# A graph layer and a routed feed-forward layer: two sets of SBUF buffers change places

**Trace summary.** How to read it: one execution, slowest core, us unless ns; L and a number is a source line. 1 busy time by engine, 2 the same in 40 slices (tenths; PEclk the granted TensorE clock), 3 DMA queues, 4 the chain that set the end, 5 groups by cost and what they waited for, 6 DMA issues and landing times.

```text
span 982.2 us, 14769 instructions
## 1 busy us (share of the span) xinstructions
PE 973.2 (99%) x5499; PEld 859.9 (88%) x5499; DVE 553.2 (56%) x1049; ACT 373.3 (38%) x600; POOL 387.6 (39%) x408
## 2 busy tenths in 40 slices
PE   9999999999999999999999999999999999999998
PEld 5888788788998888898989999898989998888888
DVE  6867666676557553454455445454555455555555
ACT  6743443434343433333333333333333343333332
POOL 1124334344307067707071634537071608523330
PEclk9999999999999999999999999999999999999999
DMA  9687877977631144332433535262433311322221
GB/s 336 197 241 236 267 240 233 273 236 231 208 113 65 33 140 160 115 65 65 91 119 71 168 82 185 71 184 90 92 92 72 107 37 45 92 65 65 65 63 41
DMA packets 109240, 131.36 MB, mean 134 GB/s; under 512 B 66320, under 2 KB 83984, under 8 KB 109168
## 3 DMA queue, kind: packets, MB, share of 16 engines
q1 hardware_dynamic: 98752, 99.60, 35.8%
q0 software_dynamic: 10416, 30.81, 8.8%
HBM read 92.11 MB, written 38.27 MB: 133 GB/s over the span
## 4 chain that ended last, share of the span: by engine, by line
PE 94%; DVE 2%; POOL 2%; issue 1%; ACT 1%; DMA 0%; POOLq 0%; DVEq 0%; ACTq 0%
PE bank L1417 45%; PE bank L1445 23%; PE bank L1324 21%; PE bank L1343 2%; PE bank L1317 2%; DVE adj_l L914 1%; POOL W L624 1%; PE bank L1359 1%; POOL gathered L700 1%; PE bank L1380 1%; DVE logit_hl L994 1%; POOL W L622 0%; PE bank L1373 0%; PE bank L1372 0%; DMA gathered<-y_dram,pos 0%
## 5 line engine op out<-in xcount | busy, mean ns | idle before, releaser
L1417 PE MATMUL bank<-xTc_h,W 128*128 128x512 f32 (+2 forms) x1488 | 455.9, 368 | 0.0
L1417 PEld LDWEIGHTS bank<-xTc_h,W 128*128 128x128 f32 x1488 | 275.5, 188 | 34.9
L1417 PE MATMUL bank<-xTc_l,W 128*128 128x512 f32 (+2 forms) x744 | 274.4, 369 | 0.0
L1191 DVE TENSOR_TENSOR g<-bank,sil 128x512 f32<-128x512 f32 (+2 forms) x186 | 116.5, 626 | 241.7 <-ACT sil L822 241.5
L1445 PE MATMUL bank<-W,gT_h 128*128 128x256 f32 x1302 | 243.4, 284 | 1.9 <-DVE gT_l L1204 1.8
L1445 PEld LDWEIGHTS bank<-W,gT_h 128*128 128x128 f32 x1302 | 210.6, 190 | 16.5 <-DVE gT_l L1204 6.7
L822 ACT ACTIVATE sil<-bank 128x512 f32<-128x512 f32 (+2 forms) x186 | 101.5, 546 | 323.6 <-PE bank L1417 323.5
L1324 PE MATMUL bank<-adj_h,xn_hl 128*128 128x512 f32 (+1 forms) x664 | 202.2, 380 | 2.2 <-DVE adj_l L914 2.0
L1445 PE MATMUL bank<-W,gT_l 128*128 128x256 f32 x651 | 183.9, 282 | 0.0
L1204 DVE TENSOR_TENSOR gT_l<-g,gT_h 128x512 fp32r<-128x512 f32 (+2 forms) x185 | 131.5, 711 | 82.0 <-ACT gT_h L828 82.0
L622 POOL TENSOR_SCALAR W<-raw_w 128x512 fp32r<-128x512 f32 x87 | 66.1, 760 | 254.3 <-PE bank L1445 221.3
(11 more groups left out here) (118 smaller groups left out, 578.3 us busy)
## 6 DMA issues: line engine op xcount, KB each, us to landing
adj_raw<-adj_in SPq DMA_DIRECT2D x65, 512.0 KB, 4.3
raw_w<-experts_in SPq DMA_DIRECT2D x30, 768.0 KB, 4.4
adj_raw<-adj_in SPq DMA_DIRECT2D x26, 384.0 KB, 4.5
sorted_dram<-zrow POOLq DMA_DIRECT2D x54, 128.0 KB, 4.2
sorted_dram<-zrow POOLq DMA_DIRECT2D x20, 256.0 KB, 4.7
xt<-sorted_dram SPq DMA_DIRECT2D x64, 64.0 KB, 2.3
y_dram<-y_ring SPq DMA_DIRECT2D x8, 512.0 KB, 3.3
xt<-sorted_dram SPq DMA_DIRECT2D x64, 48.0 KB, 4.2
```

Of the source, the lines that this page charges most:

```text
L1191: dve.tensor_tensor(g[b][:, 0:n * P], bank[2 * b + 1][:, 0:n * P], sil[b][:, 0:n * P], ALU.mult).then_inc(s_chunk_product, 1)
L1417: mm = pe.matmul(dst[:, 0:n * P], w, moving, start=(k == 0), stop=(k == 3 * DC - 1))
```

**Timings so far.**

- measured: 983.58 us
- profiled execution, time and span: 984.13 us, 982.2 us
- granted TensorE clock: 1.000
- TensorE busy: 973.2 us, 99%
- VectorE, ScalarE, GpSimd busy: 56%, 38%, 39%
- the chain that ended last: PE 94%; L1417 45%, L1445 23%, L1324 21%
- up matmuls (L1417), xTc_h and xTc_l moving: 455.9 and 274.4 us
- down matmuls (L1445), gT_h and gT_l stationary: 243.4 and 183.9 us, 1.9 us idle before them

**Reference program.**

```python
# x: (3327, 256), adj: (3327, 3327), float32
x = x + (adj @ (layernorm(x) @ w_gnn) + bias)
xf = layernorm(x)
scores = softmax(xf @ gate_w.T)            # 8 experts
topk_w, topk_i = top_k(scores, 2)
def swiglu(x, w1, w3, w2):                 # w1, w3: (768, 256), w2: (256, 768)
    return silu(x @ w1.T) * (x @ w3.T) @ w2.T
y = sum(comb[:, i:i+1] * swiglu(xf, w1[i], w3[i], w2[i]) for i in range(8))
x = x + y + swiglu(xf, sw1, sw3, sw2)      # shared expert, hidden 1536
```

**Modification.**

`xTc_h[1]`, `xTc_l[1]` (4096 bytes of a partition each) and the four buffers `gT_h`, `gT_l` (2048 bytes each) are given each other's 8192 bytes. All other buffers stay where they are, and the program is otherwise the same.

```diff
         place[0] = zx_at
-        xTc_h[1], xTc_l[1] = sb("xTc_h1", DC * WIDE, F32R), sb("xTc_l1", DC * WIDE, F32R)
+        gT_h = [sb(f"gT_h{b}", WIDE, F32R) for b in range(2)]
+        gT_l = [sb(f"gT_l{b}", WIDE, F32R) for b in range(2)]
+        assert place[0] <= tables_at
...
         sil = [sb(f"sil{b}", WIDE) for b in range(2)]
         g = [sb(f"g{b}", WIDE) for b in range(2)]
-        gT_h = [sb(f"gT_h{b}", WIDE, F32R) for b in range(2)]
-        gT_l = [sb(f"gT_l{b}", WIDE, F32R) for b in range(2)]
+        xTc_h[1], xTc_l[1] = sb("xTc_h1", DC * WIDE, F32R), sb("xTc_l1", DC * WIDE, F32R)
         shared_here = place[0]
```

**After the run.** Change in run time: -0.3%.

The changed kernel takes 980.61 us (median of 8 runs, 980.27 to 981.15) against 983.66 us (983.35 to 984.30): 3.05 us less, a ratio of 0.997 with a 95% interval of 0.996 to 0.998. Its profiled execution has a span of 978.5 us at a granted TensorE clock of 1.000, against 982.2 us before.

What follows compares the result with a forecast made beforehand. The prediction took TensorE to bound the kernel where the change acts. 1008 matmuls x 6.6 ns = 6.7 us off, with nothing charged for the gated product: 983.6 - 6.7 = 976.9 us, range 975.5 to 984.3.

Steps and rivals of the forecast that it cites:

- TensorE's pace as the bound: Expert stage: matmuls follow without a gap, only 1.8 us of waiting for the gated product, so copies and subtractions move nothing.
- The extra 6.6 ns read from two stages: Up projection against aggregation, 233.3 against 226.7 ns a matmul: the price of a moving slice filling exactly one 2048-byte line.
- rival that made no difference: Up projection: the 6.6 ns belongs to accumulation order or the weights' place; time stays at 983.6 us; chance of same 0.28.
- The gain for all 1008 matmuls: Up matmuls of the fourteen four-tile odd jobs: each saves 6.6 ns, 6.7 us in all.
- The gated product, charged with nothing: Down projection: an aligned stationary operand costs nothing, as the aggregation's projection has one at 280 ns against 284.
- The way to a slower kernel: Up projection: slices straddling a 2048-byte boundary while weights load cost 6.6 ns more, giving 990.3 us; chance of slower 0.12.

**Why the kernel got faster, and why by less than half of what was forecast.**

**The cause.** TensorE bounds the kernel, and its stream got faster because of where its two operands start relative to each other. In the up projection the moving operand is the turned rows and the stationary one, loaded for the next matmul while this one streams (weight loads are busy for 88% of the span beside TensorE's 99%), is `W`, which starts 1760 bytes past a multiple of 2048. Before, the turned rows started on a multiple of 2048, and a 512-column matmul followed the last after 233.3 ns. The change starts the second pair 1760 bytes past, like `W`, and the pace falls towards 226.7 ns. With only that pair moved the kernel took 979.05 us against 983.74. With the pair 32 bytes further it took 983.72 us, and 64 bytes further 984.01 us, so all of the gain hangs on where the pair starts. With the turned rows left alone and `W` (with the buffers placed behind it, the gated product among them) moved by 32 bytes instead, to 256 bytes short of a multiple, it took 977.18 us, and the jobs of the pair that the change does not touch got faster too. So it is the difference of the two starts that counts. Equal starts modulo 256 bytes bring the fast pace for 512 columns, a difference of 32 or 64 bytes does not. Whether the length that counts is 128 or 256 bytes stays open, as both fit the runs. What the change as a whole gave has three main parts, read from the distances between starts (a block is the run of up or down matmuls of one hidden slice): 2.33 us less in the up blocks of odd four-tile jobs, which stream the moved pair, 2.20 us less in the down blocks, whose stationary operand moved, and 1.43 us more in the up blocks of three-tile jobs, whose operands did not move. That the two reads disturb each other in SBUF is a guess; the traces show the pace, not the reads.

The Trainium skill, "TensorE: Matmul & The Clock Gate", section "Step-by-step: what each phase is for", says that loading the next tile's weights does not steal SBUF read bandwidth from the running matmul. These runs do not bear that out in full: with `W`, the operand that is loaded, moved by 32 bytes and the streamed one left where it was, the distance between matmul starts went from 233 to 227 ns, so the place of the load does act on the running stream, and the measurement decides. Whether it acts by bandwidth is not shown. The same page's section "Wait — 56ns, not 53.3ns?" has 215.7 ns for warm matmuls of 512 columns; the fastest pace that the 512-column streams here settle at is 226.7 ns.

**TensorE's pace as the bound: right.** The forecast let only the stream of matmuls count and no copy or subtraction. TensorE's idle time for the gated product was 1.9 us before and 2.1 us after, and by the distances between starts the stream of up and down matmuls is 3.35 us shorter, where the measured time is 3.05 us shorter. One gap does grow, which the idle column does not show, since the records overlap: in the eight routed four-tile jobs the last up matmul of slice 1 is followed by the first down matmul of the job after 285 ns before, 317 ns with the change and 329 ns with the pair of turned rows moved alone (medians). What TensorE waits for there stays open; over eight jobs it is a few tenths of a us.

**The extra 6.6 ns read from two stages: right in size, wrong in cause.** The forecast compared the aggregation's 226.7 ns with the up projection's 233.3 ns and put the gap down to a moving slice that fills exactly a 2048-byte line. That reading gave the right direction for this change. It was still wrong: with the pair started 1792 bytes past a multiple no slice of it lies on one, and the kernel was as slow as before (983.72 us), and with `W` moved the slices stayed on a multiple and became fast (2.75 us a block, 977.18 us). The aggregation was fast because its two operands both start 1760 bytes past a multiple. The forecast's rival that made no difference had two halves: the accumulation order, which is the same in every run and so falls, and the weights' place, which came nearer, though the change does not leave the time at 983.6 us as that rival had it.

**The gain for all 1008 matmuls: too large, about 2 us of the shortfall.** The forecast took 1008 x 6.6 ns = 6.7 us. With the pair moved alone the odd four-tile blocks gave 4.21 us. The forecast gave every one of them the pace of a settled stream. The first five matmuls of a block, behind the down matmuls, still take 232 ns each, and only the last seven run at 227 ns: 2.75 us a block where the sum had 2.72, some 2.2 us over the 84 blocks. The run with that pair moved alone was 4.7 us faster, not 6.7.

**The gated product, charged with nothing: wrong, and the other 1.6 us (4.7 to 3.05).** The forecast compared 280 ns for the graph layer's projection, which has such an operand, with 284 ns for the down matmuls and took nothing from it. The 4 ns were a gain: in the kernel before, that projection (stationary operand on a multiple of 2048, moving one 1760 bytes past) takes 127.56 - 124.72 = 2.84 us for 24 matmuls of 256 columns, 118.3 ns each, against 120 ns in the down blocks.

```profile
124.72 0.28 PE L1343 MATMUL bank<-w_gnn_h,zx_h 128*128 128x256 f32 x1
...
127.56 0.40 PE L1324 MATMUL bank<-adj_h,xn_hl 128*128 128x512 f32 x1
```

The gated product's move to a multiple of 2048 puts it out of step with `W` (their starts are no longer equal modulo 256), which is the moving operand of the down matmuls. Moved alone it made the kernel 2.1 us faster: 2.26 us less in the down blocks, where 256-column matmuls follow one another after 118 instead of 120 ns, and 0.79 us less in the odd four-tile up blocks, against 1.02 us more in the up blocks of three-tile jobs, whose own operands have not moved. The two halves of the change are not additive: 4.69 + 2.12 = 6.8 us apart and 3.05 us together. The lost part lies mostly in the odd four-tile up blocks, which give 4.21 us with the turned rows moved, 0.79 us with the gated product moved and only 2.33 us with both: entered from down matmuls whose operands are out of step, such a block runs unevenly (224 to 236 ns) for nine matmuls in four of the six slices before it reaches 226 to 227 ns, where it took five, and ends on one of 235 ns. Why the pace carries over from block to block stays open. The three-tile blocks cost 1.43 us more on top. With the turned rows moved and the gated product left where it was, the kernel is 1.6 us faster than the changed one (979.05 against 980.61 us, each run beside a kernel before within 0.1 us of the other's).

**The way to a slower kernel:** it did not come about. Slices that straddle a 2048-byte boundary cost nothing by themselves: the up blocks with a start of 1760 are the fast ones, at 2.77 us with the change and 2.75 us with the pair moved alone, against 2.80 us before.

**What to carry to other kernels.**

Where TensorE is busy all the time and loads new weights for each matmul, compare the distance from start to start of equal shapes in different stages; if it differs, look at the byte addresses of the two operands modulo 256. In this kernel, streams of 512 float32 columns ran fastest with both operands starting equally, and one line that shifted the weights by 32 bytes was worth twice the change (6.6 against 3.05 us). It is not a rule for every shape: the 256-column down matmuls gained from unequal starts, and cost the blocks behind them part of it. Measure the parts of such a change apart, since a block inherits its pace from the block ahead of it and the parts do not add up.

**What the runs showed of the hardware that was not expected.**

- The distance between matmul starts depends on the difference of the operands' starts: for 512 columns, 226.7 ns once settled at equal starts modulo 256 bytes, 233 to 234 ns on average with differences of 32 and 64 bytes.
- Equal starts are not best for all shapes: 256-column down matmuls ran at 120 ns with equal starts and at 118 ns on average with unequal ones, and 384-column up matmuls at about 174 ns either way as long as the down blocks ahead of them had equal starts.
- The pattern is the same from job to job: before the change the same position of the same slice shows the same distance within about 1 ns in almost all routed units of four tiles, and with a start of 1792 the turned rows repeat the pattern that they had at 0; the two starts are the same modulo 256, 32 bytes from `W`.
- The state carries over: moving the stationary operand of the down matmuls alone changed the up blocks of three-tile jobs from 2.08 to 2.12 us.
